# A gated scan layer with two norms: another order of the first 16 units, of the first loads and of the norms

### Which function is being tuned?

```python
def gated_scan(x):                     # x: (8, 4096, 1024) f32
    g = einsum('bsd,de->bse', x, Wg) + bg
    v = einsum('bsd,de->bse', x, Wv) + bv
    d = einsum('bsd,de->bse', x, Wd) + bd
    a = 0.001 + 0.998 * sigmoid(d)
    return linear_scan(sigmoid(g) * tanh(v), a)     # h[s] = a[s] * h[s-1] + x_scan[s]

def mix(x):
    x_prev = x shifted by one position, zero first
    r = sigmoid(einsum(mu_r * x + (1 - mu_r) * x_prev, W_r))
    k = einsum(mu_k * x + (1 - mu_k) * x_prev, W_k)
    return r * einsum(square(relu(k)), W_v)

x = layernorm(x + gated_scan(x))
x = layernorm(x + mix(x))
```

### Which lines change?

The first 16 units no longer alternate between tiles 0 and 1: blocks 0 and 1 go tile by tile, block 2 alternates, then tile 0 goes through blocks 3 to 7, and then tile 1 does. The norms of tiles 0 to 4 move from the slots 19, 25, 31, 37, 43 to 14, 20, 27, 35, 43, with the buffers of the scanned tiles dealt out anew. Weight block 1 now comes as f32 by the hardware queue, ahead of x of tile 1, and is cast on VectorE; GpSimd's queue begins with blocks 2 and 3 once block 2 of x of tile 1 is there. VectorE's list for the first two units is written out, with the casts among the products and scans. A later x tile is loaded in two transfers in place of four.

```diff
-UNITS = [(t, k) for k in range(NB) for t in (0, 1)] + [(t, k) for t in range(2, T) for k in range(NB)]
+
+UNITS = [(0, 0), (0, 1), (1, 0), (1, 1), (0, 2), (1, 2), (0, 3), (0, 4), (0, 5), (0, 6), (0, 7),
+         (1, 3), (1, 4), (1, 5), (1, 6), (1, 7)]
+UNITS += [(t, k) for t in range(2, T) for k in range(NB)]
 UIDX = {tk: u for u, tk in enumerate(UNITS)}
 NU = len(UNITS)
 NSLOT = NU + NB * T
 END = NSLOT
 
 
-STAT_AT = {0: 19, 1: 25, 2: 31, 3: 37, 4: 43}
-STAT_AT.update({t: 8 * t + 11 for t in range(5, T)})
+STAT_AT = {0: 14, 1: 20}
+STAT_AT.update({t: 8 * t + 11 for t in range(2, T)})
...
-    squares = (4, 8, 15, 16) if t == 0 else (at - 5, at - 5, at - 4, at - 3) if t < 5 else (at - 8, at - 6, at - 3, at - 3)
+    squares = (at - 6, at - 5, at - 3, at - 3) if t == 1 else (at - 8, at - 6, at - 3, at - 3)
...
-    ADD1_AT[at - 4 if t < 5 else at - 3] = t
+    ADD1_AT[at - 3] = t
...
-ZUSE = {0: (0, 1), 1: (1, 1), 2: (2, 1), 3: (3, 1), 4: (1, 2), 5: (0, 2), 6: (1, 3), 7: (0, 3)}
+ZUSE = {0: (0, 1), 1: (1, 1), 2: (2, 1), 3: (0, 2), 4: (1, 2), 5: (0, 3), 6: (1, 3), 7: (0, 4)}
...
-            def load_first(t):
-                for k in range(NB):
-                    sp.dma_start(out=xf[t][:, k * N:(k + 1) * N],
-                                 in_=xt[t, k // 2][:, (k % 2) * N:(k % 2 + 1) * N]).then_inc(s_xf[t][k], 16)
-
-            load_first(0)
-            for gi, w in enumerate((wg_d, wv_d, wd_d)):
-                sp.dma_start(out=wf[:, gi * 1024:(gi + 1) * 1024], in_=w[0]).then_inc(s_wf[gi], 16)
+            def load_first(t, k):
+                sp.dma_start(out=blk(xf[t], k),
+                             in_=xt[t, k // 2][:, (k % 2) * N:(k % 2 + 1) * N]).then_inc(s_xf[t][k], 16)
+
+            def load_w(f, k, arrived):
+                for gi, w in enumerate((wg_d, wv_d, wd_d)):
+                    sp.dma_start(out=f[:, gi * 1024:(gi + 1) * 1024], in_=w[k]).then_inc(arrived[gi], 16)
+
+            for k in range(NB):
+                load_first(0, k)
+            load_w(wf, 0, s_wf)
             sp.dma_start(out=bpk[:, :], in_=bpk_d).then_inc(s_bpk, 16)
-            load_first(1)
+            load_w(wf1, 1, s_wf1)
+            for k in range(NB):
+                load_first(1, k)
 
             def load_res(u):
                 t, k = UNITS[u]
-                sp.wait_ge(s_z, u - 3 if u >= 20 else u - 11)
+                sp.wait_ge(s_z, u - 3 if u >= 20 else u - 7)
...
-                for c in (2 * h, 2 * h + 1):
-                    g.dma_start(out=xin[t % 3][:, 2 * c * N:(2 * c + 2) * N],
-                                in_=xt[t, c]).then_inc(s_xbf[t % 3], 16)
+                g.dma_start(out=xin[t % 3][:, 4 * h * N:(4 * h + 4) * N].rearrange("p (c n) -> p c n", c=2),
+                            in_=xt[t, 2 * h:2 * h + 2].rearrange("c p n -> p c n")).then_inc(s_xbf[t % 3], 16)
...
-            g.wait_ge(s_xf[1][3], 16)
-            for k in range(1, 4):
-                load_wa(k)
+            g.wait_ge(s_xf[1][2], 16)
+            load_wa(2)
+            load_wa(3)
...
-                if s == 4:
-                    load_x(2, 0)
-                    load_x(2, 1)
-                if s in (16, 17, 25, 33, 41):
-                    t = {16: 3, 17: 4, 25: 5, 33: 6, 41: 7}[s]
+                if s in (5, 12, 17, 25, 33, 41):
+                    t = {5: 2, 12: 3, 17: 4, 25: 5, 33: 6, 41: 7}[s]
                     load_x(t, 0)
                     load_x(t, 1)
...
+            def cast_x(t, k):
+                v.wait_ge(s_xf[t][k], 16)
+                v.tensor_copy(out=blk(xbf[t], k), in_=blk(xf[t], k)).then_inc(s_xc[t], 1)
+
+            def cast_w(gi, k):
+                w, f, arrived = (wgb, wvb, wdb)[gi], (wf, wf1)[k], (s_wf, s_wf1)[k]
+                v.wait_ge(arrived[gi], 16)
+                v.tensor_copy(out=w[:, k * 1024:(k + 1) * 1024],
+                              in_=f[:, gi * 1024:(gi + 1) * 1024]).then_inc(s_wc, 1)
+
             for k in range(NB):
-                v.wait_ge(s_xf[0][k], 16)
-                v.tensor_copy(out=blk(xbf[0], k), in_=blk(xf[0], k)).then_inc(s_xc[0], 1)
-            for gi, w in enumerate((wgb, wvb, wdb)):
-                v.wait_ge(s_wf[gi], 16)
-                v.tensor_copy(out=w[:, 0:1024], in_=wf[:, gi * 1024:(gi + 1) * 1024]).then_inc(s_wc, 1)
+                cast_x(0, k)
+            for gi in range(3):
+                cast_w(gi, 0)
             v.wait_ge(s_bpk, 16)
             v.wait_ge(s_const, 4)
 
             v.tensor_scalar(out=omu[:, :], in0=bpk[:, 24:40], scalar1=-1.0, scalar2=1.0,
                             op0=ALU.mult, op1=ALU.add).then_inc(s_omu, 1)
             v.wait_ge(s_omu, 1)
-
-            for k in range(NB):
-                v.wait_ge(s_xf[1][k], 16)
-                v.tensor_copy(out=blk(xbf[1], k), in_=blk(xf[1], k)).then_inc(s_xc[1], 1)
...
-            for s in range(END):
+            cast_w(0, 1)
+            product(0)
+            cast_w(1, 1)
+            cast_w(2, 1)
+            scan(0)
+            for k in range(4):
+                cast_x(1, k)
+            product(1)
+            cast_x(1, 4)
+            cast_x(1, 5)
+            scan(1)
+            for k in range(6, NB):
+                cast_x(1, k)
+
+            for s in range(2, END):
...
-                if t == 0:
-                    p.wait_ge(s_xc[0], NB)
-                elif t >= 2:
-                    p.wait_ge(s_xbf[t % 3], 64 * (t // 3 + (t % 3 == 2)))
-                elif k == 0:
+                if u == 2:
                     for kc in range(NB):
                         p.wait_ge(s_xc[1], kc + 1)
-                        for gi, w in enumerate((wgb, wvb, wdb)):
+                        for gi, (w, freed) in enumerate(((wgb, s_sg), (wvb, s_xs), (wdb, s_sd))):
+                            if kc == 0:
+                                p.wait_ge(freed, u - 1)
                             mm = p.matmul(out=bank[b + gi][:, :], lhsT=wt(w, 0, kc), rhs=blk(xin[1], kc),
                                           start=(kc == 0), stop=(kc == NB - 1))
                             if kc == NB - 1:
                                 mm.then_inc(s_trio, 1)
                     return
+                if u == 0:
+                    p.wait_ge(s_xc[0], NB)
+                if t >= 2 and k == 0:
+                    p.wait_ge(s_xbf[t % 3], 32 * (t // 3 + (t % 3 == 2)))
                 for gi, (w, freed) in enumerate(((wgb, s_sg), (wvb, s_xs), (wdb, s_sd))):
-                    if k == 0 and t == 0:
-                        p.wait_ge(s_wc, gi + 1)
-                    elif t < 2:
+                    if t == 0 and k < 2:
+                        p.wait_ge(s_wc, 3 * k + gi + 1)
+                    elif t == 0:
                         p.wait_ge(s_wa[k][gi], 16)
                     if u >= 2:
                         p.wait_ge(freed, u - 1)
```

More of the change, by code:

```diff
@@ L139, in build_nc @@
         s_const, s_bpk = sem("const"), sem("bpk_in")
-        s_wa = [[sem(f"w{g}{k}_in") for g in "gvd"] for k in range(NB)]
+        s_wa = {k: [sem(f"w{g}{k}_in") for g in "gvd"] for k in range(2, NB)}
         s_xf = [[sem(f"xf{t}_{k}_in") for k in range(NB)] for t in range(2)]
-        s_wf = [sem(f"wf_{g}_in") for g in "gvd"]
+        s_wf = [sem(f"wzero_{g}_in") for g in "gvd"]
+        s_wf1 = [sem(f"wone_{g}_in") for g in "gvd"]
         s_xc, s_wc = [sem("x0_cast"), sem("x1_cast")], sem("w_cast")
@@ L146, in build_nc @@
         s_xres = [sem(f"xres{i}_in") for i in range(4)]
-        s_st = [[sem(f"z{i}_out{h}") for h in range(2)] for i in range(4)]
+        s_st = [[sem(f"z{i}_out{h}") for h in range(2)] for i in range(3)]
         s_y1 = [sem(f"y1_{k}_in") for k in range(NB)]
@@ L164, in build_nc @@
         block = es.enter_context(nc.Block())
-        zx = wkb[:, :].bitcast(F32)
         zqb = zq[:, :].bitcast(BF16)
@@ L169, in build_nc @@
         wf = wob[:, :].bitcast(F32)
+        wf1 = wkb[:, :].bitcast(F32)
         y1buf = [y1a, z1]
@@ L183, in zcols @@
                 return rb[(q - T) % 2][:, lo * N:hi * N]
[L184 to L188, removed]
+            return (z0, z1, y1a)[ZUSE[q][0]][:, lo * N:hi * N]
         def z3(q, h):
@@ L276, in _ @@
                     store(Q_FOURTH[s], 1)
-                if s == 46:
+                if s == 44:
                     for k in range(NB):
@@ L365, in _ @@
                     load_wa(4 + s)
-                if s == 4:
-                    load_x(2, 0)
-                    load_x(2, 1)
-                if s in (16, 17, 25, 33, 41):
-                    t = {16: 3, 17: 4, 25: 5, 33: 6, 41: 7}[s]
+                if s in (5, 12, 17, 25, 33, 41):
+                    t = {5: 2, 12: 3, 17: 4, 25: 5, 33: 6, 41: 7}[s]
                     load_x(t, 0)
                     load_x(t, 1)
-                if s == 45:
-                    g.wait_ge(s_st[3][0], 16)
-                    g.wait_ge(s_st[3][1], 16)
+                if s == 40:
+                    g.wait_ge(s_st[2][0], 16)
+                    g.wait_ge(s_st[2][1], 16)
```

(9 more changed lines are left out.)

### What does the profiler show before the change?

One profiled execution on the slowest core, in us unless ns is written; L12 is line 12 of the kernel. 1 busy time (PEld: TensorE's weight loads), 2 busy tenths in 40 slices (PEclk: granted clock), 3 DMA queues, 4 the chain that ended last, 5 costly groups with the idle time before them and its releaser, 6 DMA issues.

```text
span 719.3 us, 11820 instructions; the slowest of 8 cores (715.6 to 719.3 us)
## 1 busy us (share of the span) xinstructions
PE 693.6 (96%) x3209; PEld 320.1 (45%) x3271; DVE 506.7 (70%) x504; ACT 439.8 (61%) x664; POOL 372.9 (52%) x387
## 2 busy tenths in 40 slices
PE   7899999999999999999999999999999999999993
PEld 3344444444443444444444444444444444444472
DVE  3544566596968778788977768486775848778467
ACT  0344344837374664675859595794949669495753
POOL 0684768759495888768570613416061241605232
PEclk9999999999999999999999999999999999999997
DMA  8899007477749388934133340605124060421123
GB/s 242 163 165 174 5 1 108 90 213 131 205 64 261 106 174 225 248 78 167 45 127 109 115 121 15 220 1 182 53 95 142 1 234 1 153 82 59 60 118 117
DMA packets 41391, 87.58 MB, mean 122 GB/s; under 512 B 3696, under 2 KB 5744, under 8 KB 39536
## 3 DMA queue, kind: packets, MB, share of 16 engines
q1 hardware_dynamic: 31584, 68.74, 29.4%
q0 software_dynamic: 9744, 18.09, 16.4%
HBM read 71.35 MB, written 33.55 MB: 146 GB/s over the span
## 4 chain that ended last, share of the span: by engine, by line
PE 81%; DVE 5%; issue 5%; POOL 4%; DMA 2%; SPq 1%; ACT 1%; DVEq 0%; POOLq 0%; ACTq 0%
PE b L811 43%; PE b L787 34%; POOL zs L344 2%; DMA wrb<-xt 2%; PE b L845 1%; PE psm L820 1%; DVE z L605 1%; DMA wgb<-wg 1%; SPq L230 1%; DVE zq L614 1%; DVE acc L619 1%; POOL aa L321 1%; DVE wkb L605 1%; PE psq L822 1%; DVE zqs L623 1%
## 5 line engine op out<-in xcount | busy, mean ns | idle before, releaser
L589 DVE TENSOR_TENSOR_SCAN z<-aa,carry,sg 128x512 f32<-128x512 f32 x48 | 73.4, 1529 | 53.9 <-POOL carry L328 35.8
L811 PE MATMUL b<-kab,wob 128*128 128x512 bf16 x439 | 97.4, 379 | 0.5
L350 POOL TENSOR_TENSOR r<-r,y1a 128x512 f32<-128x512 f32 x32 | 37.1, 1183 | 110.9 <-DVE r L654 110.9
L787 PE MATMUL b<-xbf,wgb 128*128 128x512 bf16 x370 | 89.4, 383 | 4.2 <-DMA wgb<-wg 2.2
L787 PE MATMUL b<-xbf,wvb 128*128 128x512 bf16 x364 | 88.0, 381 | 0.9 <-DVE sg L577 0.3
L787 PE MATMUL b<-xbf,wdb 128*128 128x512 bf16 x370 | 88.2, 379 | 0.4
L460 ACT ACTIVATE rl<-b 128x512 f32<-128x512 f32 x64 | 37.9, 594 | 74.4 <-PE b L811 62.6
L321 POOL TENSOR_SCALAR aa<-aa 128x512 f32<-128x512 f32 x64 | 44.6, 696 | 61.4 <-ACT aa L427 58.6
L421 ACT ACTIVATE sg<-b,bpk_s 128x512 f32<-128x512 f32 x64 | 44.0, 687 | 47.2 <-PE b L787 24.9
L427 ACT ACTIVATE aa<-b,bpk_s 128x512 f32<-128x512 f32 x64 | 44.1, 689 | 46.1 <-PE b L787 45.0
L350 POOL TENSOR_TENSOR r<-r,z 128x512 f32<-128x512 f32 x24 | 27.8, 1181 | 83.5 <-DVE r L654 83.5
(11 more groups left out here) (124 smaller groups left out, 1236.5 us busy)
## 6 DMA issues: line engine op xcount, KB each, us to landing
yt<-r SPq DMA_DIRECT2D x14, 1024.0 KB, 5.1
xres<-xt SPq DMA_DIRECT2D x48, 256.0 KB, 4.4
y1d<-z SPq DMA_DIRECT2D x12, 1024.0 KB, 5.5
z<-y1d SPq DMA_DIRECT2D x32, 256.5 KB, 6.4
y1a<-y1d SPq DMA_DIRECT2D x24, 256.5 KB, 6.3
xbf<-xt POOLq DMA_DIRECT2D x16, 256.0 KB, 8.2
y1a<-xt SPq DMA_DIRECT2D x8, 256.0 KB, 6.5
wrb<-xt SPq DMA_DIRECT2D x8, 256.0 KB, 12.2
```

Of the source, the lines that this page charges most:

```text
L350: g.tensor_tensor(out=zb, in0=zb, in1=y1now(t, k), op=ALU.add).then_inc(s_res, 1)
L589: v.tensor_tensor_scan(out=zcols(t, k, k + 1), data0=ring(aa, u, 2), data1=ring(sg, u, 2), initial=carry[:, k:k + 1], op0=ALU.mult, op1=AL ...
L787: mm = p.matmul(out=bank[b + gi][:, :], lhsT=wt(w, k, kc), rhs=blk(xin[t % 3], kc), start=(kc == 0), stop=(kc == NB - 1))
L811: mm = p.matmul(out=bank[gidx % 6][:, :], lhsT=wt(w, k, kc), rhs=blk(rhs, kc), start=(kc == 0), stop=(kc == NB - 1))
```

### How fast was the old version?

| what | before |
| --- | --- |
| time, median of 3 | 721.79 us |
| the profiled execution's own time, and its span | 720.96 us, 719.3 us |
| TensorE busy | 693.6 us, 96% of the span |
| VectorE, ScalarE, GpSimd busy | 506.7, 439.8, 372.9 us |
| TensorE's share of the chain that ended last | 81% |
| two units of the first layer, start to start in the chain | 10.79 us (33.09 to 43.88) |
| granted TensorE clock from 20 to 30 us, 30 to 40 us, 40 to 50 us | 0.92, 0.91, 1.00 |
| TensorE busy of 30 us from 130 us, of 50 us from 200 us, of 50 us from 300 us | 28.52, 48.19, 49.79 us |

### Faster or slower?

New time over old: 1.0026, so close to no change.

The changed kernel took 723.61 us against 721.63 us (medians of ten runs each): ratio 1.0026, 95% interval 1.0018 to 1.0035. It is slower by about 2 us. In some executions the cores of one die or of both show a lower granted clock and the time is some per cent longer (one of the ten after, 787.5 us); the ratios and intervals, and the times and means over cores of what follows, leave these out.

A forecast was written before the change was run, and what follows sets the result against it. The prediction took TensorE, busy for 96% of the span, to bound the kernel. From 721.8 us it took 3.4 us gained at the norms and added 4.5 us lost at the start: 722.9 us, range 719.5 to 726.0 us.

The forecast's parts named there:

- The longer wait at the start: Before the third unit: six idle microseconds of TensorE, as GpSimd's affine step ends about 30.8 us; unit starts near 32.4 us.
- The slow clock behind the wait: In the third unit: the six idle microseconds before it bring the slow clock back, worth some 2 us.
- The loss at the start: Start of the kernel: third unit ends near 39.5 us, before at about 34.9 us; loss about 4.5 us.
- The gain from the norms: Norms of tiles 1 to 4: most of TensorE's three waits, 3.6 us in all, goes; gain about 3.4 us.
- tile 1, for which I kept 0.5 us: Norm of tile 1: it keeps 6 slots and may keep about 0.5 us of TensorE's wait.
- The sum: Whole kernel: 721.8 - 3.4 + 4.5 = 722.9 us; chance 0.42 for slower by over 0.2%.
- The other side: At the start: if GpSimd's affine step lets the third unit start by 28 us, gain 3 us, time about 715.5 us.

### Why was the prediction right, and which of its terms were off?

**The main cause of the outcome is the order of VectorE's list at the start.** A unit is 24 matmuls for one tile and one output block; the third unit of the changed kernel is the first on tile 1, and the start of the fourth splits a core's span into the start and the rest. In the kernel before, all eight casts of x of tile 1 stood ahead of the first scan; in the changed kernel they stand behind it, the scan waits for GpSimd's first affine step, and that step stands behind a wait for x and six weight issues that take 3.4 us. VectorE idled 6.61 us there and TensorE 4.62 us, and TensorE was slow for 3.6 us more. With the eight casts moved ahead of that scan, and nothing else, the kernel took 713.86 us beside 720.83 us of the kernel before (ratio 0.9912, where the change as it stands has 1.0026). That is some 8 us, and most of it is the start: the fourth unit began at 31.25 us on the mean core in place of 38.9 us. The store wait told below was smaller in that execution too (it cost TensorE at most 1.3 us, in place of 2.9 us). With the affine step moved ahead of the six issues instead, the wait went on to the last two casts, behind the second scan (4.09 us of TensorE), and the ratio was 0.9998.

The Trainium skill says in "TensorE: Matmul & The Clock Gate", section "Architectural detail: the array is 16× 32×32, not 1× 128×128", that the queues of ScalarE and VectorE are strictly first in, first out. The trace agrees: the casts stood ready behind the scan, and then four of them ran in 1.82 us without a wait.

- **The longer wait at the start: right.** I forecast the affine step's end near 30.8 us and the third unit's start near 32.4 us; they came at 30.1 and 32.1 us on the slowest core. Some steps on the way were off: three weight parts 1.6 us apart, from 21.1 us on, make 25.9 us and not 25.5 us (block 2 of x came at 25.3 us); the issues began 0.7 us behind that arrival and not 1.2 us, a figure read where GpSimd waited for the block after it; and TensorE stood for 4.62 us and not six, as its second unit ended at 27.5 us and not at 26 us.
- **The slow clock behind the wait: right.** I put it at some 2 us. After the idle 4.62 us the matmuls started 0.43 us apart in place of 0.216 us, and the unit took 6.86 us in place of 5.18 us, so 1.7 us; the granted clock from 30 to 40 us was 0.83. With the casts moved ahead the slowest core had neither wait nor slow stretch there, and the granted clock from 20 to 50 us was 1.00 on all eight cores.
- **The loss at the start, 4.5 us: about right for the slowest core, too small for the others.** It was worked out on the slowest core of the kernel before, whose start was the longest of all: its fourth unit began at 34.8 us, on the mean core at 33.2 us. On that core the slow clock was there before the change as well, behind the wait of 2.15 us for weight block 1, and its third unit took the same 6.86 us; on the other seven cores that unit had taken 5.2 to 5.9 us. From slowest core to slowest core, 34.8 to 39.0 us, the loss was 4.2 us; on the mean core, 33.2 to 38.9 us, it was 5.7 us.
- **The gain from the norms, 3.4 us: too small where no store was in the way, too large on the longest cores.** On the six cores on which TensorE lost little or nothing by the new store wait (told below) the rest fell from 684.4 to 679.8 us in the mean, by 4.6 us; even tile 1, for which I kept 0.5 us, no longer waits. On the two longest cores it fell by 1.1 and 2.3 us. With the first loads and lists put back as they were and only the rest of the change kept, the kernel took 717.61 us, ratio 0.9957 (0.9941 to 0.9974).
- **A term that was missing.** The change also moves eight loads of 256 KB in the hardware queue from behind a store to in front of it. On two cores, the longest ones, a scan of tile 6 then waited over 8 us for that store, and TensorE lost 2.7 and 2.9 us. With these loads put back two slots later the scan's wait fell to 0.6 us or less on all cores, and the rest took under 680 us on six cores. The kernel as a whole came out at a ratio of 1.0011 (0.9997 to 1.0026), about 1 us shorter; as the intervals overlap, the times alone do not show this gain, the waits do. The Trainium skill says in "DMA: Bandwidth & Descriptors", section "Queues, rings and completion order", that each DMA engine takes the descriptors of a ring in order; the late store behind 2 MB of loads agrees.
- **The sum.** 722.9 us was forecast and 723.6 us measured, with the sign right; the measured 0.26% is just above the 0.2% from which I called it slower, and its interval (0.18 to 0.35%) reaches below. From slowest core to slowest core the start cost 4.2 us and the rest gave 1.9 us, 2.3 us in all, where 4.5 - 3.4 = 1.1 us was forecast. That it came so near is partly luck: the norms gave over 1 us more than forecast where no store was in the way, and the store wait, which I had not seen, took that back and more on the longest cores.
- **A misreading that did no harm.** I had read 10.79 us of the chain of waits before as two units; they are some 50 matmuls; a unit of 24 takes 5.18 us (starts at 34.81 and 39.99 us).
- **The other side: its price near, its condition wrong.** I had put the fastest alternative at 715.5 us, if GpSimd's affine step came early enough for the third unit to start by 28 us. With the affine step moved ahead alone the third unit did start at 25.4 us on the slowest core, but stood 4.09 us in its middle, and the ratio was 0.9998. It took the casts ahead of the scan, with the affine step left late: the third unit then started at 26.7 us and ran through, and the ratio of 0.9912 is 715.3 us on the 721.63 us of the kernel before.

### What carries over to other kernels?

When work is moved into an engine's list by hand, follow each entry that waits back through the other engines' lists: here a cast with its data in place stood behind a scan, and the scan behind six DMA issues of another engine. Put entries that feed the bounding engine ahead of those that only finish a result. And when loads move in a queue, look for the store that they overtake, and who waits for its buffer.

### What did the runs show of the hardware?

- How much the start varies between cores of one execution: the fourth unit of the kernel before began between 31.0 and 34.8 us on the eight cores, with the same program. One core's trace is a weak base for a term of 2 us at the start.
- The cost of the standstill: after 3.7 to 5.5 us without a matmul the third unit of the changed kernel took 6.6 to 7.8 us on the eight cores in place of 5.18 us; on core 7 it ran its first 3.6 us at half the pace (0.43 us between starts; granted clock 0.83 from 30 to 40 us), the lower of the engine's two levels, 1.2 GHz. With the casts moved ahead the third unit followed the second without such a gap and took 5.2 to 5.4 us (granted clock 1.00 from 20 to 50 us on all eight cores).
- A shorter standstill went either way: in the kernel before, 8 matmuls behind 2.15 us without one took 3.13 us on core 6, and 1.89 us behind 2.55 us on core 3.
- The store of half a tile (1 MB) was overtaken by 2 MB of loads in the same queue and took 14.4 us to land on core 2; with the loads put back behind it, the scan that needs it could start 7.4 us after its issue (279.04 to 286.43 us). With the loads in front the scan's wait spread from 0.9 to 8.3 us over the eight cores of the changed kernel; with the loads behind it was 1.0 us at most in the kernel before and 0.6 us with the loads put back.
